# Attention by pairs of query tiles, projections as whole runs, joint products for the sink tokens

### Which function is being tuned?

```python
def _sliding_window_banned(q_len, kv_len):       # WINDOW = 128, SINKS = 4
    return (j >= SINKS) & (j < pos - WINDOW)     # i, j: query and key, pos = i here
...
q = hidden_states @ Wq.T + bq                    # 16 heads of 32; k and v likewise
...
scores = jnp.einsum('bhqd,bhkd->bhqk', q, k) * scale
scores = jnp.where(banned[None, None], -jnp.inf, scores)
probs = jax.nn.softmax(scores, axis=-1)
out = jnp.einsum('bhqk,bhkd->bhqd', probs, v)
return out @ Wo.T + bo
...
x = x + _L0_attn_ref(_layernorm(x, axis=-1), ...)
x = x + _L0_xattn_ref(_layernorm(x, axis=-1), ...)   # 4 experts, chosen by token id
x = x + _L0_ffn_ref(_layernorm(x, axis=-1), ...)     # ternary weights, 8 bit activations
```

### What does the change do?

Query tiles are taken in pairs. The copies of the transposed probabilities go back in place into the tile of the probabilities (no `probsT`), laid out so that the two query tiles of a pair lie beside each other; products with V are made once per pair, after its second unit, with 256 columns where both tiles see the key block. The sinks of four heads (4 x 4 columns) are gathered by VectorE, transposed by one instruction instead of four, and multiplied in one product with a block-diagonal copy of V's first four rows, which is placed by DMA. A projection is now one uninterrupted run of 12 products, between the second and the third slot of a unit; each unit carries at most one, and between each k and the next q stands a projection of v or of the output. Two output projections of a batch move into the next batch. ScalarE takes all four exponentials of the next unit before it copies slot 2, and VectorE both maxima before it copies slot 1. One tile, `norm`, serves for the widened reciprocals, their transposed form and the group's result. The products with the identity at the start of the experts and of the feed-forward part go from 24 each to 10 and 20. Loads of x, of the weight pieces and of the experts are issued at other places.

```diff
 SCALE = HD ** -0.5
+BAND = SINKS + 3 * P
+QUERY_PLACE = (0, 1, 3, 2)
...
-KEPT_BUSY = 24
+KEPT_BUSY = {"experts": 10, "ffn": 20}
...
-        rinv_wide = sb("rinv_wide", [P, TT, GH * HD])
-        probs = sb("probs", [P, 2, GH, SEQ])
-        probsT = sb("probsT", [P, 2, GH * P])
-        rinv_T = sb("rinv_T", [P, SEQ])
-        attn = sb("attn", [P, SEQ])
+        norm = sb("norm", [P, SEQ])
+        probs = sb("probs", [P, 2 * GH * SEQ + GH * BAND])
+        sinks = sb("sinks", [P, GH, SINKS])
+        sinks_T = sb("sinks_T", [GH * SINKS, 2, P])
+        v_sinks = sb("v_sinks", [GH * SINKS, HG, GH * HD])
         aT_hi, aT_lo = sb("aT_hi", [P, HG, SEQ], F32R), sb("aT_lo", [P, HG, SEQ], F32R)
         xres = sb("xres", [P, TT, D])
...
         def slots_of(qt):
             sink, kts, _ = blocks(qt)
-            return (["sink"] if sink else []) + kts + (["rinv"] if qt == TT - 1 else [])
+            return kts[:2] + (["sink"] if sink else []) + kts[2:] + (["rinv"] if qt == TT - 1 else [])
...
         def columns(qt, slot):
-            sink, kts, _ = blocks(qt)
-            if slot == "sink":
-                return 0, SINKS
-            at = SINKS * sink + P * kts.index(slot)
-            return at, at + P
+            at = (BAND - width(qt) if qt >= 2 else 0) if slot == "sink" else P * slot - (P - SINKS if qt >= 2 else 0)
+            return at, at + (SINKS if slot == "sink" else P)
+
+        def place_of(qt):
+            return slice(QUERY_PLACE[qt] * P, QUERY_PLACE[qt] * P + P)
...
-        AHEAD = "X0 X1 X2 X3 Q0 K0 V0 V1 V2 V3 Q1 K1 Q2 K2".split()
-        ROUND_SIDES = "Q3 K3 X0 V0 X1 V1 X2 X3 Q0 K0 V2 V3 Q1 K1 O0 O1 Q2 O2 K2 O3".split()
-
-
-
-        CARRIED = ("- Q2 K2 -", "Q3 K3 X0+V0 X1+V1", "X2+X3 Q0 K0 V2", "V3 Q1 K1 -", "O0 O1+Q2 O2+K2 O3+-")
+        AHEAD = "X0 X1 X2 X3 Q0 K0 V0 V1 V2 Q1 K1 V3 Q2 K2".split()
+        IN_ROUND = "O2 O3 Q3 K3 X0 V0 X1 V1 X2 V2 X3 Q0 K0 V3 Q1 K1 O0 Q2 K2 O1".split()
+        LATE, LAST = ("O2", "O3"), ("O2", "O3", "Q3", "K3")
+
+        PROJECTED = ("V3 Q2 K2 -", "O2 O3 Q3 K3", "V0 V1 V2 Q0", "K0 V3 Q1 K1", "O0 Q2 K2 O1")
+        TURNED = {(1, 3): "X0", (2, 0): "X1", (2, 1): "X2", (2, 2): "X3"}
+
...
+        def taken(b, name):
+            return name not in LATE if b == 0 else name in LAST if b == BATCH - 1 else True
+
...
+        def projected(b, g, qt):
+            name = PROJECTED[g].split()[qt]
+            return None if name == "-" or (g and not taken(b, name)) else name
+
+        def turned(b, g, qt):
+            return TURNED.get((g, qt)) if b < BATCH - 1 else None
+
+        def batch_of(b, name):
+            return b - 1 if name in LATE else b
...
-        stage = {"q": probs[:, 0], "k": probs[:, 1], "v": v_next, "o": xres}
+        PAIR = {0: probs[:, 0:2 * GH * SEQ].rearrange("p (u h n) -> p u h n", u=2, h=GH),
+                2: probs[:, 2 * GH * (SEQ - BAND // 2):].rearrange("p (u h n) -> p u h n", u=2, h=GH)}
+        weights = {qt: PAIR[qt // 2 * 2][:, QUERY_PLACE[qt] % 2] for qt in range(TT)}
+        stage = {"q": weights[0], "k": weights[1], "v": v_next, "o": xres}
...
+                def place_sinks():
+                    for h in range(GH):
+                        heads = v_sb[0:SINKS, 0, :].rearrange("p (g h d) -> p g h d", g=HG, h=GH)
+                        sp.dma_start(v_sinks[SINKS * h:SINKS * h + SINKS, :, HD * h:HD * h + HD], heads[:, :, h, :])\
+                            .then_inc(v_sinks_loaded, 16)
...
                 def widen(b, g):
                     pool.wait_ge(rinv_ready, b * HG + g + 1)
...
+                    pool.wait_ge(attn_split, b * HG + g)
...
                 def exps(b, g, qt, s):
                     act.wait_ge(max_ready, units_before(b, g, qt) * 2 + s + 1)
+                    at = BAND - width(qt) if qt >= 2 else 0
                     for h in (2 * s, 2 * s + 1):
-                        nc.scalar.activation(probs[:, qt % 2, h, 0:width(qt)], s_ps[:, h, 0:width(qt)], ACT.Exp,
+                        nc.scalar.activation(weights[qt][:, h, at:at + width(qt)], s_ps[:, h, 0:width(qt)], ACT.Exp,
                                              bias=neg_max[:, qt % 2, h:h + 1],
                                              accum_out=sums[:, g % 2, qt, h:h + 1]).then_inc(exp_done, 1)
 
                 def copy_slot(b, g, qt, k):
-                    rows = SINKS if slots_of(qt)[k] == "sink" else P
                     act.wait_ge(slot_transposed, slots_before(b, g, qt, k) + 1)
-                    nc.scalar.activation(probsT[0:rows, 0, :], pT_ps[0:rows, 0, :], ACT.Identity).then_inc(slot_copied[0], 1)
+                    slot = slots_of(qt)[k]
+                    if slot == "sink":
+                        out, turned_p = sinks_T[:, QUERY_PLACE[qt] % 2, :], pT_ps[0:GH * SINKS, 0, 0:P]
+                    else:
+                        a, z = columns(qt, slot)
+                        out, turned_p = weights[qt][:, :, a:z], pT_ps[:, 0, :].rearrange("p (h n) -> p h n", h=GH)
+                    nc.scalar.activation(out, turned_p, ACT.Identity).then_inc(slot_copied[0], 1)
 
                 def unit(b, g, qt, last):
...
                     nxt = (g, qt + 1) if qt + 1 < TT else (g + 1, 0)
                     more = not (last and nxt == (HG, 0))
...
                     copy_slot(b, g, qt, 0)
-                    x_of_slot(0)
                     if more:
                         exps(b, *nxt, 0)
+                        exps(b, *nxt, 1)
                     copy_slot(b, g, qt, 2)
-                    x_of_slot(2)
-                    if more:
-                        exps(b, *nxt, 1)
...
                 def copy_slot(b, g, qt, k):
                     slot = slots_of(qt)[k]
-                    out = rinv_T if slot == "rinv" else probsT[:, 1, :]
                     dve.wait_ge(slot_transposed, slots_before(b, g, qt, k) + 1)
-                    nc.vector.tensor_copy(out[:], pT_ps[:, 1, :]).then_inc(slot_copied[1], 1)
+                    if slot == "rinv":
+                        nc.vector.tensor_copy(norm[:], pT_ps[:, 1, :]).then_inc(slot_copied[1], 1)
+                    else:
+                        a, z = columns(qt, slot)
+                        nc.vector.tensor_copy(weights[qt][:, :, a:z], pT_ps[:, 1, :].rearrange("p (h n) -> p h n", h=GH))\
+                            .then_inc(slot_copied[1], 1)
 
                 def unit(b, g, qt, last):
...
                     nxt = (g, qt + 1) if qt + 1 < TT else (g + 1, 0)
                     more = not (last and nxt == (HG, 0))
...
+                    coming = b + 1 if g == 0 else b + 2
+                    prepare = g in (0, HG) and coming < BATCH
+                    name = turned(b, g, qt - 1) if qt else turned(b, g - 1, TT - 1)
+                    if name:
+                        x_lo(b, int(name[1]), side_ps[:])
                     if qt == TT - 1:
                         invert(b, g)
-                    if qt == 0 and g:
+                    if (g, qt) == (HG, 0):
                         attn_of(b, g - 1)
...
+                    if more:
+                        maxima(b, *nxt, 0)
+                        maxima(b, *nxt, 1)
+                    if qt == 0 and 0 < g < HG:
+                        attn_of(b, g - 1)
+                    if prepare and qt in (1, 2):
+                        for t in (2 * qt - 2, 2 * qt - 1):
+                            stats_of(coming, t)
+                    if qt >= 2:
+                        a, z = columns(qt, "sink")
+                        dve.wait_ge(exp_done, units_before(b, g, qt) * GH + GH)
+                        nc.vector.tensor_copy(sinks[:], weights[qt][:, :, a:z]).then_inc(sinks_gathered, 1)
+                    copy_slot(b, g, qt, 1)
+                    if prepare and qt in (1, 2):
+                        dve.wait_ge(stats_step, coming * TT + 2 * qt)
+                        for t in (2 * qt - 2, 2 * qt - 1):
+                            variance_of(coming, t)
+                    name = projected(b, g, qt)
+                    if name and name[0] == "V":
+                        v_of(b if g else -1, int(name[1]), side_ps[:], v_next if g else v_sb)
+                    if name and name[0] == "O":
+                        dve.wait_ge(side_done, nth(b, name))
+                        x1_of(batch_of(b, name), int(name[1]), side_ps[:], side_left)
+                    copy_slot(b, g, qt, 3)
                     if name and name[0] in "QK":
...
+                        qk_lo(heads_of(g, name), name[0], nth_in(b, g, name, "XQK"))
...
-                def side(b, number, name, blocks_):
-
-                    if blocks_[0] == 0:
-                        pe.wait_ge(side_left, number - 1)
-                        if name[0] == "X":
-                            pe.wait_ge(xn_ready, (b + 1) * TT + int(name[1]) + 1)
-                        if name == "O0":
-                            pe.wait_ge(attn_split, (b + 1) * HG - 1)
-                    if name == "O0" and blocks_[-1] == DK - 1:
```

(171 more changed lines are left out.)

176 lines of the change are left out of this document (80 added, 96 removed).

### What did one profiled run look like?

How to read it: one execution, slowest core, us unless ns; L and a number is a source line. 1 busy time by engine, 2 the same in 40 slices (tenths; PEclk the granted TensorE clock), 3 DMA queues, 4 the chain that set the end, 5 groups by cost and what they waited for, 6 DMA issues and landing times. The chain is left out here.

```text
span 904.2 us, 15871 instructions
## 1 busy us (share of the span) xinstructions
PE 841.8 (93%) x6104; PEld 550.1 (61%) x6126; DVE 587.3 (65%) x1036; ACT 487.0 (54%) x1036; POOL 294.8 (33%) x282
## 2 busy tenths in 40 slices
PE   3999999999999999999998887999995899999997
PEld 3765666666666766666665566888872344444443
DVE  6647755657656466556455633788873888888874
ACT  3355665545656456656455611545442676666664
POOL 1001312212321032111048633454422555544552
PEclk9999999999999999999997998999998999999999
DMA  7345421454343175134284017445314011110000
GB/s 256 71 117 141 117 72 47 118 139 142 95 117 77 42 210 148 53 81 118 59 244 106 37 45 262 169 152 206 133 47 141 2 47 47 47 36 35 13 24 36
DMA packets 36746, 91.52 MB, mean 101 GB/s; under 512 B 6655, under 2 KB 6655, under 8 KB 35008
## 3 DMA queue, kind: packets, MB, share of 16 engines
q1 hardware_dynamic: 31216, 73.97, 28.1%
q0 software_dynamic: 5456, 16.53, 5.5%
HBM read 52.71 MB, written 13.39 MB: 73 GB/s over the span
## 5 line engine op out<-in xcount | busy, mean ns | idle before, releaser
L499 ACT ACTIVATE probs<-s_ps,neg_max 128x512 f32<-128x512 f32 (+2 forms) x256 | 153.1, 606 | 33.9 <-DVE neg_max L648 33.1
L859 PE MATMUL pT_ps<-ident,probs 128*128 128x128 f32 (+1 forms) x960 | 147.3, 282 | 2.5 <-ACT probsT L506 2.5
L506 ACT ACTIVATE probsT<-pT_ps 128x512 f32<-128x512 f32 (+1 forms) x128 | 76.2, 595 | 127.9 <-PE pT_ps L859 127.3
L648 DVE TENSOR_REDUCE neg_max<-s_ps 128x2 f32<-128x1024 f32 (+2 forms) x128 | 130.5, 1020 | 17.0 <-PE s_ps L840 13.2
L668 DVE COPY probsT<-pT_ps 128x512 f32<-128x512 f32 x112 | 77.2, 690 | 84.2 <-PE pT_ps L859 83.4
L859 PEld LDWEIGHTS pT_ps<-ident,probs 128*128 128x128 f32 (+1 forms) x960 | 100.8, 134 | 35.2 <-issue 22.9
L875 PE MATMUL pv_ps<-probsT,v_sb 128*32 128x128 f32 (+1 forms) x1920 | 102.8, 286 | 6.3 <-DVE probsT L668 4.6
L1361 POOL TENSOR_TENSOR hw<-h,ln_w_sb 128x512 f32<-128x512 f32 x64 | 80.9, 1273 | 82.5 <-DVE h L1489 82.5
L833 PE MATMUL s_ps<-qk_stack 96*128 96x512 f32 (+2 forms) x256 | 93.4, 433 | 4.0 <-DVE qk_parts L584 2.0
L875 PEld LDWEIGHTS pv_ps<-probsT,v_sb 128*32 128x32 f32 (+1 forms) x1920 | 37.8, 107 | 77.5 <-issue 57.0
L379 POOL TENSOR_TENSOR rinv_wide<-rinv,one_col 128x512 f32<-128x512 f32 x16 | 16.6, 1036 | 206.7 <-DVE rinv L655 206.7
(11 more groups left out here) (225 smaller groups left out, 1646.2 us busy)
## 6 DMA issues: line engine op xcount, KB each, us to landing
qk_stack<-qk_parts SPq DMA_DIRECT2D x192, 128.0 KB
w_piece<-w_ffn SPq DMA_DIRECT2D x24, 512.0 KB
w_stage<-w_ffn SPq DMA_DIRECT2D x12, 1024.0 KB, 6.4
xres<-x POOLq DMA_DIRECT2D x4, 1024.0 KB, 6.5
xn<-x SPq DMA_DIRECT2D x12, 256.0 KB, 3.0
xn<-x SPq DMA_DIRECT2D x3, 1024.0 KB, 6.3
x<-xres POOLq DMA_DIRECT2D x3, 1024.0 KB, 4.8
xn<-c SPq DMA_DIRECT2D x2, 1024.0 KB, 5.8
```

The lines of the kernel that those rows point to most:

```text
L499: nc.scalar.activation(probs[:, qt % 2, h, 0:width(qt)], s_ps[:, h, 0:width(qt)], ACT.Exp, bias=neg_max[:, qt % 2, h:h + 1], accum_out=sum ...
L506: nc.scalar.activation(probsT[0:rows, 0, :], pT_ps[0:rows, 0, :], ACT.Identity).then_inc(slot_copied[0], 1)
L648: nc.vector.tensor_reduce(neg_max[:, qt % 2, 2 * s:2 * s + 2], s_ps[:, 2 * s:2 * s + 2, 0:width(qt)], AX.X, ALU.max, negate=True).then_inc ...
L859: last = nc.tensor.transpose(pT_ps[0:z - a, k % 2, h * P:h * P + P], probs[:, qt % 2, h, a:z], ident[:])
```

### How long did it take before?

| | before |
|---|---|
| time, median of 3 runs (lowest to highest) | 904.5 us (901.61 to 907.56) |
| profiled execution: its time, its span | 906.07 us, 904.2 us |
| mean granted TensorE clock | 0.983 |
| TensorE products busy | 841.8 us (93%) |
| VectorE busy | 587.3 us (65%) |
| ScalarE busy | 487.0 us (54%) |
| GpSimd busy | 294.8 us (33%) |

### Did it help?

| | before | after |
|---|---|---|
| time, median (lowest to highest) | 906.03 us of 4 runs (901.61 to 908.04) | 870.27 us of 4 runs (867.92 to 873.52) |
| profiled execution: its time, its span | 906.07, 904.2 us | 872.19, 870.4 us |
| mean granted TensorE clock | 0.983 | 0.957 |
| TensorE products busy | 841.8 us | 785.8 us |

What follows compares the result with a forecast made beforehand. TensorE was taken to bound attention. Projections 23, products with V 23, sinks 9 and warming products 3 made 58 us off 904.5; with 12 given back it wrote 850, leaned to 856 us, 8 in 10 between 836 and 880.

Steps and rivals of the forecast that it cites:

- The sum itself: Whole kernel: 904.5 less 58 us of gains plus 12 us given back, written as 850 us.
- lean of 6 us upwards: Forecast moved from 850 to 856 us, since nothing showed that wide slots with V keep their overlap.
- worst case: Wide slots cost twice narrow ones, each unit waits 1 us: 64 us against 35 saved, about 920; slower 0.03.
- That TensorE bounds attention: Attention rounds: TensorE, busy 99.16 us from 200 to 300 us, sets the pace until another engine takes over.
- Projections as whole runs, 23 us: Uncut projections: 31 formerly in four parts save 0.6 us each, 21 in two parts about 0.2; 23 us.
- Products with V, 23 us: Probabilities times V: overlapping records make a wide slot 0.5 us, so 84 us become 61, 23 us less.
- Sinks, 9 us: Two transposed slots per group at 0.41 us become one small transpose each: 9 us less.
- Fewer warming products, 3 us: 14 of 24 warming products (7.8 us in all) go; 3 us counted, since that phase begins with waits.
- Given back, 12 us: Units without a projection: products with V wait for ScalarE's late slot 2 copy; with the sinks' hop, 12 us lost.
- extra hop: The sinks' added step over VectorE, counted without its own price within the 12 us given back.
- two largest terms: Attention: projections as uninterrupted runs, 23 us less, and wide products with V, 23 us less.

### Why was the prediction right on the time, and where its steps were off?

The kernel took 870.27 us where 856 was predicted, with a range of 836 to 880. The change took 35 us off 906 where 48 had been expected. The main cause of the gain is that TensorE, busy for 99% of the time in the attention rounds, got 16.3 us less work per full batch, chiefly because it changes less often between kinds of product: a batch has 8 visits to products with V instead of 60, and at the 0.24 us that an added visit cost in a run, 52 visits fewer are 12.5 of the 16.3 us (an estimate). The change won 13 us less than expected, and the main cause of this shortfall is one load: with a weight piece's load issued ahead of twelve stacking DMAs instead of behind them, the changed kernel took 848.93 us, 21.3 less.

- **The sum itself.** The prediction started from 904.5, took 58 off, gave 12 back and wrote 850; the sum is 858.5, and with the same lean of 6 us upwards it would have said about 864, closer to the 870.27 measured. Its worst case, 64 us lost against 35 saved, is 933.5 and not 920.
- **That TensorE bounds attention: right.** Before, it was busy for 99.16 us of 100 (95.16 after, with the pauses), and the whole gain stands at attention's end (last score products 35.3 us earlier).
- **Projections as whole runs, 23 us: right in size.** Per full batch they went from 52.95 to 45.99 us, 7.0 us. But a good part of that was not the cost of entering a part, as the prediction had it. Cut into three parts again, away from the products with V, a projection costs 3.06 us instead of 2.86, 0.1 per part. Before, a part of three took 0.88 us when a product with V followed and 0.78 when a transpose did. The kernel with its projections in three parts took 888.91 us, 18.6 more, about half of that new waiting for copies (23 us between 100 and 400 us instead of 14), which a whole run covers.
- **Products with V, 23 us: right in size, wrong in reason.** A full batch went from 21.40 to 14.83 us. The prediction argued that the pipelined records of a slot overlap, so that twice the columns cost less than twice. They do not. Its worst case had this right (inside a lump, twice the columns cost twice as much), but not what it was to lead to. With five of six wide slots split into narrow ones, in the same place, the kernel took 871.30 us, and 64 narrow records took 1.88 us where 32 wide ones took 1.87. Four heads of 128 columns alone cost 0.357 us; eight such slots in a lump cost 1.88, so each further one adds 0.22. What pays is that the products stand together: with the wide products kept and the lump taken apart into three visits per pair, the kernel took 885.55 us, 15.3 more for 64 visits, about 0.24 us each. The products with V use 32 of the 128 columns of the array (`128*32` in the rows), all others use all of them. The Trainium skill, page "TensorEngine Tiling (Array Packing)", section "Key Properties", says that "Changing tiling mode (not just tile) drains the TensorE". The trace agrees in so far as the change costs time, 0.10 to 0.17 us on the way into a slot and 0.14 on the way out; that it is a drain no row shows. A change between kinds that use all the columns costs something too, the 0.1 us per part of a projection above. Before there were 240 such slots, each mostly alone; after there are 32 lumps.
- **Sinks, 9 us: right.** Transposes of probabilities went from 26.11 to 23.66 us per full batch, 2.45 us. The joint product is no gain by itself: it takes 0.625 us per pair, where two more narrow slots in the lump would add about 0.44 (an estimate from the 0.22 above).
- **Fewer warming products, 3 us: wrong.** Both kernels wait 5.33 us at the start of the experts for GpSimd's `e_ones`; from the experts' first output product to the end it is 339.5 and 337.7 us. Ahead of it the border between the phases grew by 3.3 us, in part since the output projections at attention's end ran at the lower clock (462 ns each instead of 402).
- **Given back, 12 us, by ScalarE's late copy in units without a projection: the step that failed, in size and in place.** The prediction priced ScalarE's copy of slot 2, late behind four exponentials in units that carry no projection. Apart from the three pauses below, TensorE waited for ScalarE's and VectorE's copies of slots for only 0.5 us between 100 and 400 us. What cost much was further back. The load of weight piece 4 stands in SyncE's queue behind a stacking of q and k that waits for the projection K0 and then takes 8.02 us to issue. It did so before too, where ScalarE's pass over the piece came 19 us after the load's issue; the change moved K0 later and the pass earlier. Now ScalarE, which works in order, stood 8.36 us at its pass over that piece; its copies came late, and TensorE paused 3.52, 4.04 and 4.59 us, once per batch. After the first pause its granted clock was 0.54 for 6 us. The pauses are 12.15 us of the 21.3. The 17.0 us at 1.2 GHz that go with them are worth about 8.5 more, an estimate that the traces bear out: the three head groups with a pause became 19.3 us shorter without it.
- **A second loss, which the prediction named and did not price by itself: VectorE's small copy of the sinks' probabilities.** It was an "extra hop" within the 12 us. TensorE waited 11.7 us for it, 9.0 of them between 400 and 500 us, in the head groups of the last batch. Its 0.16 us became up to 3.34 us when a GpSimd instruction was running, mostly in the last batch, where GpSimd splits the experts' weights in instructions of 3.6 us. Five long copies stand behind 6.7 of the 11.7 us. With that copy on ScalarE the kernel took 862.77 us, 7.5 less. The Trainium skill, page "SBUF — State Buffer", section "Who interferes with whom", says that a VectorE copy in a mode that uses two ports and a GpSimd instruction exclude each other, and that the one that comes second fully blocks; the five long copies of 32 agree, each of them ending with the GpSimd instruction beside it, and four of them starting behind it (by the trace the fifth starts 0.08 us ahead). Which mode this copy runs in no row shows.

With both losses mended the kernel took 844.75 us. The 58 us that the prediction took off were thus close (61.6 were seen); the 12 us that it gave back should have been about 25. That the 58 came so close is in part luck: its two largest terms were right in size for other reasons than the ones it gave, and 3 us of it never came.

### What carries over to other kernels?

When a change speeds up the bounding engine, or moves work on another one, go through every in-order queue beside it and ask of each instruction whether its data can be there by the new, earlier time: here one load behind twelve small DMAs cost 21.3 us, where the whole change won 35. Group products that use the array in the same way; splitting them by size costs nothing, spreading them does. A short copy from SBUF to SBUF on VectorE was long whenever it started beside a GpSimd instruction that reads and writes SBUF; where TensorE waits for such a copy, try it on another engine.

### What did the runs show of the hardware that was not expected?

- Entering the 32-column products costs 0.10 us behind a projection and 0.17 behind transposes, leaving them 0.14; for whole lumps, 64 records of 128 columns and 32 of 256 take the same time (1.88 and 1.87 us).
- A pause of 3.52 us was followed by a stretch of 6 us at a granted clock of 0.54, which by the clock lost costs about 2.8 us more (an estimate). Over all three pauses, a kernel without these 12.15 us of idle time was 21.3 us faster.
- A VectorE copy of 128 x 16 elements took 0.16 us alone and 3.34 us beside a GpSimd instruction of 3.60 us.
